# A scan's products and decays move from PSUM to SBUF

**Profiler page.** One profiled execution on the slowest core, in us unless ns is written; L12 is line 12 of the kernel. 1 busy time (PEld: TensorE's weight loads), 2 busy tenths in 40 slices (PEclk: granted clock), 3 DMA queues, 4 the chain that ended last, 5 costly groups with the idle time before them and its releaser, 6 DMA issues. The chain is left out here.

```text
span 7213.7 us, 112723 instructions
## 1 busy us (share of the span) xinstructions
PE 6401.4 (89%) x32797; PEld 2879.1 (40%) x32797; DVE 5645.5 (78%) x8273; ACT 4058.4 (56%) x6184; POOL 3119.0 (43%) x2209
## 2 busy tenths in 40 slices
PE   7878888888888888885799989898999997999999
PEld 3334444444444444443233333343333333333333
DVE  3338999999999999996678787878878784666766
ACT  4446666666666666662256656565656665445544
POOL 2118888888888888885211120202111100111111
PEclk9989999999999999997699999999999998999999
DMA  7515665556555655554110101101010100000000
GB/s 111 82 37 198 204 200 198 202 192 205 196 200 198 202 193 200 197 197 116 26 24 9 24 10 23 19 19 25 9 24 9 24 4 16 18 18 18 18 20 14
DMA packets 383772, 667.33 MB, mean 93 GB/s; under 512 B 251874, under 2 KB 261802, under 8 KB 382986
## 3 DMA queue, kind: packets, MB, share of 16 engines
q1 hardware_dynamic: 377162, 647.10, 29.7%
q0 software_dynamic: 3840, 12.85, 1.1%
q10 hardware_dynamic: 2176, 0.34, 0.0%
HBM read 591.41 MB, written 38.85 MB: 87 GB/s over the span
## 5 line engine op out<-in xcount | busy, mean ns | idle before, releaser
L1583 ACT ACTIVATE at_E<-at_ST 128x512 f32<-128x512 f32 (+3 forms) x2944 | 1412.6, 550 | 1008.7 <-PE at_ST L1443 703.7
L1690 DVE TENSOR_REDUCE at_pm<-at_MX 128x1 f32<-128x512 f32 (+3 forms) x2912 | 1681.0, 623 | 370.8 <-PE at_MX L1419 245.3
L1028 POOL TENSOR_TENSOR mb_hc<-mb_hs,mb_cs 128x785 f32<-128x785 f32 x1024 | 1746.1, 1716 | 373.0 <-DVE mb_hs L963 339.6
L732 PE MATMUL mb_PY<-mb_hc,mb_ident 128*128 128x512 f32 (+1 forms) x4096 | 1525.2, 508 | 0.0
L1419 PE MATMUL at_MX<-at_KS,at_QS 96*128 96x512 bf16 (+3 forms) x2912 | 1063.2, 372 | 93.2 <-DVE at_pm L1690 62.7
L963 DVE TENSOR_TENSOR_SCAN mb_hs<-mb_dA,mb_carry,mb_PB 128x785 f32<-128x785 f32 x576 | 1065.3, 1849 | 90.7 <-DVE mb_PB L947 30.8
L1443 PE MATMUL at_ST<-at_QS,at_KS 98*128 98x512 bf16 (+3 forms) x3488 | 946.1, 331 | 88.6 <-DMA at_QS<-at_m 73.5
L732 PEld LDWEIGHTS mb_PY<-mb_hc,mb_ident 128*128 128x128 f32 x4096 | 760.8, 197 | 629.1 <-issue 520.9
L947 DVE TENSOR_TENSOR mb_PB<-mb_du,mb_PB 128x785 f32<-128x785 f32 x768 | 737.6, 960 | 80.6 <-PE mb_PB L719 68.8
L1462 PE MATMUL at_PO<-at_E,at_V 128*32 128x512 f32 (+3 forms) x6976 | 720.9, 500 | 11.9 <-ACT at_O L1590 11.7
L864 ACT ACTIVATE mb_dA<-mb_dt,mb_a_neg 128x785 f32<-128x785 f32 x768 | 696.3, 939 | 6.0 <-issue 3.0
(11 more groups left out here) (252 smaller groups left out, 8275.6 us busy)
## 6 DMA issues: line engine op xcount, KB each, us to landing
mb_cs<-scratch_bc_rows SPq DMA_DIRECT2D x512, 785.0 KB, 4.4
mb_bs<-scratch_bc_rows SPq DMA_DIRECT2D x256, 392.5 KB, 4.3
tok_img<-in_x_dram SPq DMA_DIRECT2D x16, 784.0 KB, 13.8
at_QS<-at_parts SPq DMA_DIRECT2D x192, 52.0 KB, 2.2
at_QS<-at_parts SPq DMA_DIRECT2D x192, 48.0 KB, 2.1
at_X<-scratch_h SPq DMA_DIRECT2D x8, 800.0 KB, 6.1
mo_x<-scratch_x SPq DMA_DIRECT2D x50, 128.0 KB, 2.4
mo_h<-scratch_h SPq DMA_DIRECT2D x50, 128.0 KB, 2.5
```

The source lines that it names most:

```text
L732: mm = pe.matmul(PY[:, lo:hi], ident[:], hc[n % KB][:, lo:hi], start=False, stop=n == S - 1, skip_group_check=True)
L1028: pool.tensor_tensor(hc[n % KB][:], hs[n % KB][:], cs[:, n % KB, :], ALU.mult).then_inc(hc_r, 1)
L1583: act.activation(E[(SOFF[j] + e) % 4][:, hh, a:z], ST[ring(par, 2 * (SOFF[j] + e) + hh, 2 * NSI)][:, a:z], ACT.Exp, scale=SC).then_inc(e_r, 1)
L1690: dve.tensor_reduce(pm[:, i % 4, h, c:c + 1], MX[ring(par, TOFF[j] + n, NTI)][:, 0:w], AX.X, ALU.max).then_inc(mx_r, 1)
```

**Old kernel.**

| what | us |
|---|---|
| median of three executions | 7219.96 (7215.5 to 7220.94) |
| the profiled execution's own time | 7215.6 |
| its span in the trace | 7213.7 |
| TensorE busy in the span | 6401.4 (89%) |
| VectorE busy | 5645.5 (78%) |
| ScalarE busy | 4058.4 (56%) |
| GpSimd busy | 3119.0 (43%) |

**Reference program.**

```python
def step(h, inps):
    dt_t, B_t, C_t, u_t = inps
    dA = jnp.exp(dt_t[:, :, None] * A)
    h = dA * h + dt_t[:, :, None] * B_t[:, None, :] * u_t[:, :, None]
    y = jnp.einsum('bdn,bn->bd', h, C_t)
    return (h, y)
```

**Modification.** VectorE's product goes into a new pair of SBUF tiles, `dBv`, instead of back into PSUM. All 16 decays go to the SBUF tiles `dA`. The PSUM pairs hold only rows of B, take turns over the 12 states that use them, and are refilled once the product that read them is done, not once the scan is. So all scans read both of their tensors from SBUF.

```diff
+        dBv = [sb(f"dBv{k}", [P, N]) for k in range(2)]
...
-        B_0, P_0 = NDVE, 4
+        B_0, P_0 = NDVE, 8
...
+        def turn_of(u, n):
+            return (u * NDVE + before(n)) % 2
...
                     load_c(w, 6)
+                    load_b(w, 4)
...
                 def row(w, u, n):
-                    v = w * S + n
-                    pe.wait_ge(h_r, v - 1 + H_0)
+                    pe.wait_ge(dB_r, w * NDVE + before(n) - 1 + B_0)
...
-                        mm = pe.matmul(PB[n % 2][:, lo:hi], sel[:, n, :], bc[u % 2][:, lo:hi], start=True, stop=True)
+                        mm = pe.matmul(PB[turn_of(u, n)][:, lo:hi], sel[:, n, :], bc[u % 2][:, lo:hi], start=True, stop=True)
...
-                    if n in ON_POOL:
-                        act.wait_ge(h_r, v - 1 + H_0)
-                        dst = PB[n % 2][:, 0:N]
-                    else:
-                        act.wait_ge(h_r, v - 3 + H_0)
-                        dst = dA[n % 4][:]
-                    act.activation(dst, dt[k][:], ACT.Exp,
-                                   scale=a_neg[k][:, n:n + 1]).then_inc(dA_r, 1)
+                    act.wait_ge(h_r, v - 3 + H_0)
+                    act.activation(dA[n % 4][:], dt[k][:], ACT.Exp, scale=a_neg[k][:, n:n + 1]).then_inc(dA_r, 1)
...
-                    dve.tensor_tensor(PB[n % 2][:, 0:N], du[u % 2][:], PB[n % 2][:, 0:N], ALU.mult).then_inc(dB_r, 1)
+                    dve.wait_ge(h_r, w * S + n - 1 + H_0)
+                    i = turn_of(u, n)
+                    dve.tensor_tensor(dBv[i][:], du[u % 2][:], PB[i][:, 0:N], ALU.mult).then_inc(dB_r, 1)
...
-                        terms = (PB[n % 2][:, 0:N], dBs[i % 2][:])
+                        term = dBs[i % 2]
                     else:
                         dve.wait_ge(dB_r, w * NDVE + before(n + 1) + B_0)
-                        terms = (dA[n % 4][:], PB[n % 2][:, 0:N])
+                        term = dBv[turn_of(u, n)]
...
-                    dve.tensor_tensor_scan(hs[n % KB][:], *terms,
+                    dve.tensor_tensor_scan(hs[n % KB][:], dA[n % 4][:], term[:],
```

**Forecast.** The prediction took scans and GpSimd's work in turn to bound the scan stage: 1874 + 2415 = 4289 us, +1504 us, or 8724 us in all, less some 120 us: 8600 us, range 8300 to 8900.

**Outcome.** Run time went up by 15.7%.

The changed kernel takes 8348.17 us (8345.4 to 8350.83), against 7217.73 us for the kernel before in the same series: a ratio of 1.157, 95% interval 1.155 to 1.159.

A forecast was written before the change was run, and what follows sets the result against it.

The forecast's parts named there:

- VectorE sets the pace, and GpSimd is busy nearly as long: In the scan stage before the change, VectorE is busy 2623 of 2785 us and sets the pace; GpSimd is busy 2415.
- Scans and GpSimd's products take turns: In the scan stage, all 1,024 scans would read two SBUF tensors and exclude GpSimd's two-SBUF reads instead of running beside them.
- The stage is the sum of 1874 us of scans and GpSimd's 2415, 4289 us: Scan stage after the change: 1,024 scans x 1.83 us plus GpSimd's busy time, +1504 us, before taking off some 120 us.
- VectorE's products are hidden under GpSimd: In the scan stage, VectorE's 738 us of products run beside GpSimd's work and add nothing to the sum.
- The removed waits give at most 162 us: In the scan stage, row matmuls no longer wait for scans and four decays start earlier, saving at most VectorE's 162 us outside busy time.

**Why the prediction was right in its direction and mechanism, and too high by 252 us.**

**The main cause.** The change made all 1,024 scans of VectorE read both operands from SBUF, while GpSimd reads two SBUF tensors nearly all the time; the two then take turns instead of running side by side, and the scan stage goes from 2785 to 3920 us. What shows it: the changed kernel with nothing but the second operand of the scans put back to PSUM (a raw row of B, the products left out of the scan, and the row matmuls waiting for the scans again) takes 7209.4 us, 0.9994 of the kernel before (0.9985 to 1.0004), and the changed kernel with GpSimd's products with C and du*B replaced by zero writes of 784 of their 785 columns takes 7313 us instead of 8348, in one execution.

**VectorE sets the pace, and GpSimd is busy nearly as long: right.** Before, GpSimd was busy for 2415 of 2785 us and VectorE for 2623. Two engines that both fill a stage are the worst pair to make take turns: neither has much idle time to pay from.

**Scans and GpSimd's products take turns: right.** It was read from one row of another phase, a VectorE product of 0.19 us that took 0.84 us and ended 0.05 us after the GpSimd product it had begun in. In the changed kernel a GpSimd instruction that begins inside a scan ends 1.4 to 1.6 us after it. The rule is on VectorE's side the number of SBUF inputs: with the product moved alone, the 12 scans of a unit on two SBUF tensors took 2.3 us and the four with one operand in PSUM stayed at 1.84; with the decays moved alone it was the other way round.

The Trainium skill, "SBUF — State Buffer", section "Who interferes with whom", says that a VectorE instruction with two SBUF inputs contends with a GpSimd instruction that reads SBUF, "not with one that only writes it". The runs agree on both halves: zero writes of 0.75 us pass beside scans of 1.80 us, and a read of one column waits 1.3 us for the scan to end.

**The stage is the sum of 1874 us of scans and GpSimd's 2415, 4289 us: this is the step that failed in size.** The sum charged GpSimd its 2415 us and each of the 1,024 scans its recorded 1.83 us, and took off only 120 us, for overlapping ends and perhaps shorter scans. The stage is 3920 us, 369 less. GpSimd's term held; the term that was too large is the scans'. GpSimd's busy time in the stage, waits included, went from 2415 to 3901 us, so a scan added 1485 / 1024 = 1.45 us to the stage's pace and not 1.83: 2415, 1485 and 19 us of idle time make up the 3920. Single instructions say the same. In the kernel before, GpSimd's sum for dt (line 1007) and its products with C (line 1028) stand undisturbed:

```profile
L1007 POOL TENSOR_TENSOR mb_dt<-mb_relu,mb_sp 128x785 f32<-128x785 f32 x64 | 118.4, 1849 | 54.9 <-ACT mb_sp L852 54.9
...
2040.75 1.57 POOL L1028 TENSOR_TENSOR mb_hc<-mb_hs,mb_cs 128x785 f32<-128x785 f32 x1 [0.48 <-DVE mb_hs L963]
...
2044.77 1.84 POOL L1028 TENSOR_TENSOR mb_hc<-mb_hs,mb_cs 128x785 f32<-128x785 f32 x1 [0.65 <-DVE mb_hs L963]
```

The products come in two lengths, about 1.57 and 1.85 us, half of them each; why is not shown. In the changed kernel a sum for dt that began inside a scan took 3.33 us instead of 1.85, and the product behind it, one of the shorter kind, 3.06 us instead of 1.57: 1.48 and 1.49 us more. Of GpSimd's 1,408 instructions in the stage 1,016 are longer by about that much, and the others are as long as before.

The rest of a scan lies at the handovers, where each of the two runs for about 0.2 us beside the other. That sum for dt ended 1.64 us after the scan it had waited for, 0.21 us less than its undisturbed length, and the next scan (1.85 us undisturbed) ended 1.65 us after that sum. The row from which the prediction took the conflict already shows such an overlap: the product of 0.19 us ended 0.05 us after the GpSimd product, so 0.14 us of it had run beside it.

**VectorE's products are hidden under GpSimd: right.** The products keep one PSUM operand and take 945 ns, against 960 before. Their 726 us cost nothing beside GpSimd, which is busy or waiting for a scan for 3901 of the stage's 3920 us.

**The removed waits give at most 162 us: none of it was seen.** With the scans back on PSUM, the other moves of the change made no difference that can be measured (0.9994). That kernel's row matmuls wait for the scans again, so the looser wait of the rows was not tried by itself. In the changed kernel GpSimd leaves 19 us of the stage idle, so time won on VectorE's waits could hardly show.

**What to carry to other kernels.**

Before moving an operand of VectorE from PSUM to SBUF, count how many SBUF inputs the instruction then has and what GpSimd reads meanwhile: one PSUM operand kept 1,024 scans out of GpSimd's way, and was worth 1130 us here. When two engines must take turns, take the busy time of the one that will set the pace and add what it waits for each instruction of the other, which is less than that instruction's recorded length: here 1.45 us per scan of 1.83. Then take off the idle time that can pay for it. So the first collisions are cheap (0.45 us per scan, with 4 of 16 colliding), and all 16 are dear (1.10 us per scan), when the idle time is used up.

**What the runs showed of the hardware that was not expected.**

A GpSimd read that comes during a scan waits for the scan's end however little it reads: one column, 0.19 us alone, took up to 1.79 us. And the profile counts that waiting as work: from the kernel before to the changed one, GpSimd's busy time went from 3119.0 to 4605.7 us with not one instruction more, so a fuller engine in this table can be one that stands and waits.
